# Three orders in a transformer tower: causal tiles a row later, SwiGLU's product turned round, six ring slots in top-k attention

## The chip, the cores and the metric

One core of one Trainium2 chip runs the whole program. The metric is the device time of one execution in microseconds; lower is better. Before the change three runs took 2066.61, 2067.34 and 2067.94 us.

## What is computed

Four sequences of 1024 tokens with 64 features go through five layers, all in fp32: a gated token mix (A), relative-position attention (B), causal attention with RoPE and a SwiGLU mixture of experts (C and M), top-k cosine attention (D), and a GELU mixture of experts (E). The change touches C, M and D:

```python
scores = jnp.where(causal, q @ k.T / sqrt(HD), -1e30)           # C, 4 heads of 16
y = softmax(scores) @ v
for e in range(8):                                              # M, 8 experts, 2 chosen per token
    hh = silu(flat @ w1[e].T) * (flat @ w3[e].T)
    out = out + weights[:, e:e + 1] * (hh @ w2[e].T)
topk_vals, topk_inds = jax.lax.top_k(cos_sim, 64)               # D
attn = softmax(zeros.at[..., topk_inds].set(topk_vals)) @ value
```

## The kernel before

The program is written by hand for each engine: every engine has its own in-order list of instructions, and semaphores tie the lists together. A loop over the four sequences runs stages B, C, M, D, E one after another; the A stage of the next sequence is woven into D and E. Products in fp32 precision are made of two matmuls, one with a rounded "hi" part and one with the "lo" rest.

**PSUM.** There are eight banks of 128 x 512: `S[0]` and `S[1]` are two banks each (scores, or in M the gate product in the first half and the up product in the second), `R[0]` and `R[1]` are one bank each (the ring of transposed tiles, or in M the gates spread over the rows), `C[0]` and `C[1]` collect the context or the experts' sum.

**Attention (class `Attend`).** A step list made by `attend_steps` gives the order for all engines. A step "S" is a row of 128 queries: TensorE makes its scores (in C by `scores_c`, L1207 and L1210), VectorE takes the row maximum (`row_max`, L1635), ScalarE the exp (L1398, issued one "S" step later). Two banks hold scores, so the scores of row n+2 wait for the exp of row n. Four rows are a group. A step "T" turns one 128 x 512 tile of the group before: four transposes on TensorE (L835) into a ring slot, ScalarE copies it rounded (`take_hi`, L862), VectorE subtracts (`take_lo`, L868). With two slots the transposes of a tile wait for the `take_lo` of the tile before the last (`wait_slot`). A step "AV" multiplies a tile into the context (L850 hi, L853 lo); it is put into the list when three tiles (`SPLIT`) are waiting, before the next tile, or after a score row. In C row n has (n mod 8 + 1) x 128 columns, so groups have four tiles and eight tiles in turn, and eight rows are one head. The tiles of a group are spread over the four rows that follow it, the first ones right after the first row.

In D all "S" steps come first. Then VectorE searches the threshold of the 64 largest, masks the rows (`only_chosen`, L2093; five before the tiles and three between them), ScalarE takes the exp (`sparse_exp`, L1554, four before the tiles and four between them), and 16 tiles follow. After the search TensorE's one-element product in `S[0]` is read by VectorE before any mask.

**SwiGLU (M).** 12 blocks of expert rows times two halves of the tokens are 24 blocks n. TensorE's `gate_and_up` makes the block's gate and up products (four matmuls, L1066 and L1067) in `S[n % 2]`; ScalarE takes silu of the gate half (L1506); `spread` (L1243) puts the gate weights in `R[n % 2]`; VectorE multiplies silu by the spread gate into `gated` (L1956) and that by the up half into `hidden` (L1961); ScalarE copies `hidden` rounded (`hidden_hi`, through `copy`, L1385), GpSimd subtracts (`hidden_lo`, L991), and TensorE's `down` (L1251, L1255) multiplies both parts, three blocks later. `hidden_hi` of block n writes a buffer that `down` of block n-3 reads, so it waits for that. TensorE's round n is: spread n+1, down n-3, gate and up n+2. ScalarE's round n is: silu n, `hidden_hi` n-1. Before the loop two blocks of gate and up are made; then, while VectorE works out the gates (L1935 to L1949), filler matmuls (`keep_busy`, L1112) run; the gates are turned (L1238), copied (L1385) and split (`gates_lo`, L1721), and the first spread follows.

Of the kernel before, what the change touches and what calls it, by code (L numbers as in the profile page):

```python
# [89 lines left out]
def attend_steps(groups, last_chunk, fix=False, prep=False, flush=False):  # L90

    steps = []
    for hh in range(H if prep else 0):
        steps += [("P", hh, k) for k in range(PREP)] + ([] if hh else [("V", 0, 0)])
    waiting = []  # L100

    def product():
        if len(waiting) == SPLIT:
            steps.append(("AV",) + waiting.pop(0))

    late = []

    def transpose(t):
        product()
        steps.append(("T",) + t)  # L110
        waiting.append(t)

    for g in range(groups + 1):
        todo = [(g - 1, j) for j in range(last_chunk(g - 1) + 1)] if g else []
        for a in range(4):
            if g < groups:
                steps.append(("S", 4 * g + a, 0))
                if fix:
                    steps.append(("F", 4 * g + a, 0))
                product()  # L120
            while late:
                transpose(late.pop(0))
            if g == groups and a == 0 and flush:
                steps += [("AV",) + t for t in waiting]
                waiting.clear()
            due = todo[len(todo) * a // 4:len(todo) * (a + 1) // 4]
            if fix and len(due) > 1:
                late.append(due.pop())
            for t in due:
                transpose(t)  # L130
    for t in late:
        transpose(t)
    return steps + [("AV",) + t for t in waiting]
# [5 lines left out]
def build(nc, t, out):  # L139
    with ExitStack() as ctx:  # L140
# [604 lines left out]
        class Attend:  # L745


            def __init__(self, name, groups, causal=False, prep=False):
                self.name, self.groups, self.causal = name, groups, causal
                self.scores_read = "scores_used" if name == "D" else "probs"  # L750
                self.steps = attend_steps(groups, lambda g: 4 * (g % 2) + 3 if causal else NC - 1, name == "B", prep, name != "D")
                if name == "D":
                    self.steps.sort(key=lambda s: s[0] != "S")
                self.t_at = {s[1:]: i for i, s in enumerate(x for x in self.steps if x[0] == "T")}

                self.ring = [s for s in self.steps if s[0] in "TF"]
                self.slot = {s: k for k, s in enumerate(self.ring)}

                self.wide = [s for s in self.steps if s[0] in "SP" and (s[0], s[2]) != ("P", 2)]
                self.turn = {s: k for k, s in enumerate(self.wide)}  # L760
# [8 lines left out]
            def wait_slot(self, eng, k):  # L769

                if k < 2:
                    return
                kind, x, j = self.ring[k - 2]
                if kind == "T":
                    eng.wait_ge(self.s("lo"), self.t_at[(x, j)] + 1)
                else:
                    eng.wait_ge(self.s("fixed"), 2 * x + 2)

# [25 lines left out]
            def tensor(self, pe, scores, values, fix=None, prepare=None, make_values=None, after_scores=None, tail=None):  # L804
                for kind, x, j in self.steps:
# [23 lines left out]
                    elif kind == "T":  # L829
                        k, w = self.slot[(kind, x, j)], self.width(x, j)  # L830
                        self.wait_slot(pe, k)
                        for a in range(w // P, 4):
                            if j == 0:
                                pe.wait_ge(self.s("probs"), 4 * x + a + 1)
                            ins = nc.tensor.transpose(R[k % 2][:, chunk(a)], probs[:, x % 2, a, chunk(j)], ident[:])  # L835
# [21 lines left out]
            def take_hi(self, act, x, j):  # L857
# [4 lines left out]
                nc.scalar.activation(probsT[:, 0, m % SPLIT, w:HALF], R[k % 2][:, w:HALF], ACT.Copy)\  # L862
                    .then_inc(self.s("hi"), 1)

            def take_lo(self, dve, x, j):
                m, k, w = self.t_at[(x, j)], self.slot[("T", x, j)], self.width(x, j)
                dve.wait_ge(self.s("hi"), m + 1)
                nc.vector.tensor_tensor(probsT[:, 1, m % SPLIT, w:HALF], R[k % 2][:, w:HALF],  # L868
# [10 lines left out]
        for seq in range(B):  # L879
            AD.woven = more = seq < B - 1  # L880
            by_vector_rows = BY_VECTOR[more]
            with nc.Block() as block:  # L882
# [167 lines left out]
                def _(pe):  # L1050
# [215 lines left out]
                    def gate_and_up(n):  # L1266
                        if n >= 2:
                            pe.wait_ge(sem("M_hidden"), n - 1)
# [9 lines left out]
                    keep_busy(4)  # L1278
                    pe.wait_ge(sem("M_gates_lo"), 2)
                    spread("M", 0, 0, 0)  # L1280
                    for n in range(2 * NQ + SPLIT):
                        m = n + 1
                        if m < 2 * NQ:
                            if m >= 2:
                                pe.wait_ge(sem("M_gated"), m - 1)
# [3 lines left out]
                        if n + 2 < 2 * NQ:  # L1289
                            gate_and_up(n + 2)  # L1290
# [90 lines left out]
                def _(act):  # L1381
# [119 lines left out]
                    for n in range(2 * NQ + 1):  # L1501
# [5 lines left out]
                        if n == 0:  # L1507
                            gates_hi("M")
                        else:
                            hidden_hi("M", n - 1)  # L1510
# [79 lines left out]
                def _(dve):  # L1590
# [358 lines left out]
                    v.tensor_tensor(gates[:], gates[:], e_bcast(gs[:, 0]), ALU.mult).then_inc(sem("M_gates"), 1)  # L1949
                    gates_lo("M")  # L1950
                    for n in range(2 * NQ):
                        dve.wait_ge(sem("M_silu"), n + 1)
                        dve.wait_ge(sem("M_spread_gate"), n + 1)
                        if n >= 3:
                            dve.wait_ge(sem("M_hidden"), n - 2)
                        v.tensor_tensor(gated[:, n % 3, :], activated[:, n % 3, :], R[n % 2][:], ALU.mult)\  # L1956
                            .then_inc(sem("M_gated"), 1)
                        dve.wait_ge(sem("M_gated"), n + 1)
                        dve.wait_ge(sem("M_up"), n + 1)
                        hidden_free("M", n)  # L1960
                        v.tensor_tensor(hidden[:, n % 3, :], gated[:, n % 3, :], S[n % 2][:, half(1)], ALU.mult)\  # L1961
                            .then_inc(sem("M_hidden"), 1)
                    step(v.tensor_tensor(h[:], h[:], f_tok[:], ALU.add))
# [338 lines left out]
```

## Time and profile before

| | |
|---|---|
| median of three runs | 2067.34 us (2066.61 to 2067.94) |
| the profiled execution | 2063.43 us, its span 2061.6 us |
| TensorE matmul | 1576.3 us busy, 76% of the span |
| VectorE | 1582.4 us, 77% |
| ScalarE | 1171.6 us, 57% |
| GpSimd | 453.0 us, 22% |
| mean granted TensorE clock | 0.859 of full speed |

The profile is of one execution. PE is TensorE, DVE is VectorE, ACT is ScalarE, POOL is GpSimd. An engine's busy share is an average over stages that have different limits, so it says little about one stage. Timeline rows give the start, the duration, the engine, the line and what was read and written; a bracket at the end tells how long the engine was idle just before and which instruction ended that. Tiles go by the names under which their memory was first declared: `probs` is also SwiGLU's `activated`, `gated` and `hidden`, and `v_d` also its gate rows. Matmuls are pipelined: one of 512 columns takes 0.39 us from start to end, but the next starts 0.23 us after it at the upper clock.

### The profile page before, as it was taken

What the parts mean: (1) busy time and instruction counts of PE and PEld (TensorE: products, weight loads), DVE (VectorE), ACT (ScalarE), POOL (GpSimd) and SP (SyncE); (2) the same over time, 40 slices, a digit from 0 to 9 for tenths busy, and PEclk for the clock granted to TensorE, in tenths of its full rate; (3) what the DMA queues carried; (4) which work ended last, traced back from release to release, by engine and by line L of the source; (5) the groups of instructions that cost most, each with busy time, mean ns of one, the idle gap of its engine ahead of it and who ended that gap; (6) DMA issues with size and microseconds to landing.
All of it is one profiled execution on the core that took longest, in us unless ns stands there. A gap on an engine that the chain in (4) does not pass through costs nothing. (4 is left out here: it accounts for less than half of the span.)

```text
span 2061.6 us, 22718 instructions
## 1 busy us (share of the span) xinstructions
PE 1576.3 (76%) x7528; PEld 1148.0 (56%) x7528; DVE 1582.4 (77%) x2716; ACT 1171.6 (57%) x2066; POOL 453.0 (22%) x334
## 2 busy tenths in 40 slices
PE   4579878874879978884687988888387897887077
PEld 2368656633557856651556865664255785665055
DVE  5389776887578977779667988778867897767966
ACT  3147474575636737456474755556655673745647
POOL 5220101500440000331063000060134201024106
PEclk9799888897889979877798997898798997988579
DMA  7340200021032110003005120002202402001000
GB/s 282 111 119 11 93 1 26 21 92 42 6 84 65 35 67 1 26 21 123 11 6 122 31 97 0 26 3 71 73 9 53 99 11 92 1 1 62 0 11 6
DMA packets 33848, 103.57 MB, mean 50 GB/s; under 512 B 9114, under 2 KB 17628, under 8 KB 30253
## 3 DMA queue, kind: packets, MB, share of 16 engines
q1 hardware_dynamic: 32672, 99.07, 15.7%
q10 hardware_dynamic: 1053, 3.01, 0.4%
q8 instruction: 59, 0.97, 0.2%
q14 instruction: 64, 0.52, 0.1%
HBM read 67.27 MB, written 9.31 MB: 37 GB/s over the span
## 5 line engine op out<-in xcount | busy, mean ns | idle before, releaser
L868 DVE TENSOR_TENSOR probsT<-ring,probsT 128x512 fp32r<-128x512 f32 (+3 forms) x512 | 323.2, 637 | 97.0 <-ACT probsT L862 95.9
L862 ACT ACTIVATE probsT<-ring 128x512 fp32r<-128x512 f32 (+3 forms) x512 | 284.5, 558 | 181.5 <-PE ring L835 180.0
L835 PE MATMUL ring<-columns_sb,probs 128*128 128x128 f32 x1856 | 314.0, 287 | 64.7 <-ACT probs L1554 32.3
L835 PEld LDWEIGHTS ring<-columns_sb,probs 128*128 128x128 f32 x1856 | 232.4, 146 | 149.0 <-DVE probsT L868 51.9
L991 POOL TENSOR_TENSOR probsT<-probs,probsT 128x512 fp32r<-128x512 f32 x192 | 250.1, 1303 | 203.8 <-ACT probsT L1385 197.0
L1398 ACT ACTIVATE probs<-scores,nmax 128x1024 f32<-128x1024 f32 (+7 forms) x256 | 236.7, 925 | 59.0 <-DVE nmax L1635 58.8
L1635 DVE TENSOR_REDUCE nmax<-scores 128x1 f32<-128x1024 f32 (+7 forms) x256 | 252.3, 987 | 12.0 <-PE scores L1210 6.3
L513 POOL TENSOR_TENSOR st<-st,exponents 128x8 f32<-128x8 f32 (+2 forms) x36 | 53.9, 1501 | 759.2 <-DVE st L1916 359.6
L850 PE MATMUL context<-probsT,v_pad 128*128 128x512 f32 x448 | 199.8, 446 | 0.0
L1385 ACT ACTIVATE probsT<-probs 128x512 fp32r<-128x512 f32 x224 | 141.5, 632 | 76.4 <-PE context L1255 47.2
L853 PE MATMUL context<-probsT,v_pad 128*128 128x512 f32 x448 | 171.5, 383 | 5.9 <-DVE probsT L868 5.9
L1066 PE MATMUL scores<-rounded,region 128*128 128x512 f32 x320 | 138.8, 434 | 9.8 <-DVE probs L1961 6.1
L1067 PE MATMUL scores<-rounded,region 128*128 128x512 f32 x320 | 134.6, 421 | 0.0
L2161 DVE TENSOR_TENSOR probs<-probs,ring 128x512 f32<-128x512 f32 x128 | 86.6, 683 | 48.1 <-PE ring L1243 40.6
L1251 PE MATMUL context<-probsT,region 128*128 128x512 f32 x224 | 97.1, 434 | 20.7 <-POOL probsT L991 19.6
L1536 ACT ACTIVATE unread<-probs,cut 128x1024 f16<-128x1024 f32 x76 | 86.3, 1136 | 32.2 <-DVE cut L2045 25.7
L1207 PE MATMUL scores<-q_late,q 128*128 128x512 f32 (+1 forms) x192 | 75.3, 452 | 32.4 <-ACT probs L1398 24.2
L853 PEld LDWEIGHTS context<-probsT,v_pad 128*128 128x128 f32 x448 | 87.2, 195 | 11.6 <-DVE probsT L868 11.5
L1255 PE MATMUL context<-probsT,region 128*128 128x512 f32 x224 | 90.7, 405 | 0.0
L850 PEld LDWEIGHTS context<-probsT,v_pad 128*128 128x128 f32 x448 | 88.5, 198 | 1.8 <-ACT probsT L862 0.8
L1320 PE MATMUL scores<-exponents,cut 128*1 128x1 f32 x8 | 0.8, 163 | 113.3 <-DVE cut L2087 113.3
L1575 ACT ACTIVATE probs<-scores,columns_sb 128x512 f32<-128x512 f32 x128 | 86.8, 678 | 0.1
(411 smaller groups left out, 3594.0 us busy)
## 6 DMA issues: line engine op xcount, KB each, us to landing
region<-kept_m_hi SPq DMA_DIRECT2D x4, 2304.0 KB, 11.7
region<-kept_e_hi SPq DMA_DIRECT2D x4, 2048.0 KB, 9.3
region<-kept_m_lo SPq DMA_DIRECT2D x4, 1536.0 KB, 6.6
a_gate<-in_gateT SPq DMA_DIRECT2D x12, 512.0 KB, 3.5
halves<-in_gateT SPq DMA_DIRECT2D x12, 512.0 KB, 4.5
q_late<-q SPq DMA_DIRECT2D x16, 256.0 KB, 4.1
region<-kept_e_lo SPq DMA_DIRECT2D x4, 1024.0 KB, 4.8
region<-region SPq DMA_DIRECT2D x12, 256.0 KB, 4.5
```

The lines of the kernel that those rows point to most:

```text
L835: ins = nc.tensor.transpose(R[k % 2][:, chunk(a)], probs[:, x % 2, a, chunk(j)], ident[:])
L850: nc.tensor.matmul(C[x % 2][:, w:HALF], values(x, j), probsT[:, 0, m % SPLIT, w:HALF], start=(x < 2 and j == 0), stop=False, skip_group_ch ...
L853: nc.tensor.matmul(C[x % 2][:, w:HALF], values(x, j), probsT[:, 1, m % SPLIT, w:HALF], start=False, stop=(x >= self.groups - 2 and j == last),
L862: nc.scalar.activation(probsT[:, 0, m % SPLIT, w:HALF], R[k % 2][:, w:HALF], ACT.Copy)\
L868: nc.vector.tensor_tensor(probsT[:, 1, m % SPLIT, w:HALF], R[k % 2][:, w:HALF], f(probsT[:, 0, m % SPLIT, w:HALF]), ALU.subtract).then_inc ...
L991: nc.gpsimd.tensor_tensor(probsT[:, 1, n % SPLIT, :], hidden[:, n % 3, :], f(probsT[:, 0, n % SPLIT, :]), ALU.subtract)\
L1066: mm(bank, hi, x_stack[:, half(j)], start=True, stop=False)
L1067: return mm(bank, lo, x_stack[:, half(j)], start=False, stop=True)
L1251: mm(C[j][:], weights[:, q, :], probsT[:, 0, m % SPLIT, :], start=(q == 0), stop=False, skip_group_check=True)
L1385: return fn(dst, src, ACT.Copy)
L1398: fn(probs[:, g % 2, a, 0:w], att.bank("S", x, 0)[:, 0:w], ACT.Exp, bias=nmax[:, x:x + 1], accum_out=rsum[:, x:x + 1])\
L1635: v.tensor_reduce(nmax[:, n:n + 1], att.bank("S", n, 0)[:, 0:width], X, ALU.max, negate=True)\
```

## The change

It has three parts.

1. In causal attention each group's tiles start one row later: after the group's first row no tile comes, the kept tiles follow the next row's scores, and the last tile goes behind the first row of the next group. For a group of eight the new order of tiles behind the rows is none, 3, 2, 2, then 1 behind the next group's first row; for a group of four none, 2, 1, none, then 1. For the last group nothing changes.
2. In SwiGLU VectorE multiplies silu by the up product first (`silu_by_up` into `gated`) and that by the spread gate second (`hidden`). This frees `S[n % 2]` before the gates are known, so four blocks of gate and up are made ahead instead of two; the third and fourth take the place of four filler matmuls. In the loop TensorE's round n is: spread n+1, down n-3, gate and up n+4. ScalarE's round n is: silu n, `hidden_hi` n-2. VectorE's is: `hidden` n, `silu_by_up` n+2.
3. In top-k attention the tiles go through six ring slots: `R[0]`, `R[1]` and the four score banks.

```diff
-def attend_steps(groups, last_chunk, fix=False, prep=False, flush=False):
+def attend_steps(groups, last_chunk, fix=False, prep=False, flush=False, lag=False):
...
+            if lag and g < groups:
+                kept_back = len(due) if a == 0 else int(len(due) > 1 or a == 3)
+                late += due[len(due) - kept_back:]
+                due = due[:len(due) - kept_back]
             for t in due:
                 transpose(t)
...
-                self.steps = attend_steps(groups, lambda g: 4 * (g % 2) + 3 if causal else NC - 1, name == "B", prep, name != "D")
+                self.steps = attend_steps(groups, lambda g: 4 * (g % 2) + 3 if causal else NC - 1, name == "B", prep, name != "D", causal)
...
+                self.slots = [R[0][:], R[1][:]] + ([S[k // 2][:, half(k % 2)] for k in range(4)] if name == "D" else [])
...
-                if k < 2:
+                if k < len(self.slots):
                     return
-                kind, x, j = self.ring[k - 2]
+                kind, x, j = self.ring[k - len(self.slots)]
...
+            def slot_of(self, k):
+
+                return self.slots[k % len(self.slots)]
...
-                            ins = nc.tensor.transpose(R[k % 2][:, chunk(a)], probs[:, x % 2, a, chunk(j)], ident[:])
+                            ins = nc.tensor.transpose(self.slot_of(k)[:, chunk(a)], probs[:, x % 2, a, chunk(j)], ident[:])
...
                     def gate_and_up(n):
                         if n >= 2:
-                            pe.wait_ge(sem("M_hidden"), n - 1)
+                            pe.wait_ge(sem("M_gated"), n - 1)
...
                     spread_gates("M")
-                    keep_busy(4)
+                    gate_and_up(2)
+                    gate_and_up(3)
                     pe.wait_ge(sem("M_gates_lo"), 2)
                     spread("M", 0, 0, 0)
                     for n in range(2 * NQ + SPLIT):
                         m = n + 1
                         if m < 2 * NQ:
                             if m >= 2:
-                                pe.wait_ge(sem("M_gated"), m - 1)
+                                pe.wait_ge(sem("M_hidden"), m - 1)
                             spread("M", m, m % NQ, m // NQ)
                         if n >= SPLIT:
                             down("M", n - SPLIT, NQ, m_down)
-                        if n + 2 < 2 * NQ:
-                            gate_and_up(n + 2)
+                        if n + 4 < 2 * NQ:
+                            gate_and_up(n + 4)
...
-                    for n in range(2 * NQ + 1):
+                    for n in range(2 * NQ + 2):
                         if n < 2 * NQ:
                             act.wait_ge(sem("M_gate"), n + 1)
                             if n >= 3:
                                 act.wait_ge(sem("M_gated"), n - 2)
                             fn(activated[:, n % 3, :], S[n % 2][:, half(0)], ACT.Silu).then_inc(sem("M_silu"), 1)
-                        if n == 0:
+                        if n == 1:
                             gates_hi("M")
-                        else:
-                            hidden_hi("M", n - 1)
+                        elif n:
+                            hidden_hi("M", n - 2)
...
+                    def silu_by_up(n):
+
+                        dve.wait_ge(sem("M_silu"), n + 1)
+                        dve.wait_ge(sem("M_up"), n + 1)
+                        if n >= 3:
+                            dve.wait_ge(sem("M_hidden"), n - 2)
+                        v.tensor_tensor(gated[:, n % 3, :], activated[:, n % 3, :], S[n % 2][:, half(1)], ALU.mult)\
+                            .then_inc(sem("M_gated"), 1)
+
+                    silu_by_up(0)
+                    silu_by_up(1)
                     gates_lo("M")
                     for n in range(2 * NQ):
-                        dve.wait_ge(sem("M_silu"), n + 1)
+                        dve.wait_ge(sem("M_gated"), n + 1)
                         dve.wait_ge(sem("M_spread_gate"), n + 1)
...
                         hidden_free("M", n)
-                        v.tensor_tensor(hidden[:, n % 3, :], gated[:, n % 3, :], S[n % 2][:, half(1)], ALU.mult)\
+                        v.tensor_tensor(hidden[:, n % 3, :], gated[:, n % 3, :], R[n % 2][:], ALU.mult)\
                             .then_inc(sem("M_hidden"), 1)
+                        if n + 2 < 2 * NQ:
+                            silu_by_up(n + 2)
```

`take_hi` and `take_lo` read their tile from `slot_of(k)` as the transposes write it.

## Rows read from the trace of the kernel before

**Rows 1.** Windows of causal, swiglu, top-k: length, PE, PEld, DVE, ACT, POOL busy, PEclk, DMA.
```profile
776.00:816.00 40.00, 34.65 (x218) 25.51 (x216) 32.04 (x56) 31.16 (x76) 0.00 (x0) 1.00 0.00 1
859.00:888.00 29.00, 29.00 (x126) 23.32 (x125) 24.39 (x36) 19.76 (x36) 22.91 (x18) 1.00 0.00 1
998.70:1006.50 7.80, 7.70 (x46) 5.46 (x46) 4.74 (x7) 4.50 (x8) 0.00 (x0) 1.00 0.22 69
```

**Rows 2.** Waits of the whole run: who waited for whom, us in total, times, longest.
```profile
ACT probsT L1385 <- PE context L1255: 47.2, 90, 0.7
```

**Rows 3.** Timeline of one steady swiglu round, sequence 1.
```profile
876.11 0.39 PE L1255 MATMUL context<-probsT,region 128*128 128x512 f32 x1
...
876.35 0.40 PE L1066 MATMUL scores<-rounded,region 128*128 128x512 f32 x1
...
876.61 0.64 ACT L1385 ACTIVATE probsT<-probs 128x512 fp32r<-128x512 f32 x1 [0.52 <-PE context L1255]
...
877.14 0.58 ACT L1506 ACTIVATE probs<-scores 128x512 f32<-128x512 f32 x1
...
877.75 0.39 PE L1255 MATMUL context<-probsT,region 128*128 128x512 f32 x1
...
877.77 0.69 DVE L1956 TENSOR_TENSOR probs<-probs,ring 128x512 f32<-128x512 f32 x1 [0.22 <-ACT probs L1506]
877.98 0.40 PE L1066 MATMUL scores<-rounded,region 128*128 128x512 f32 x1
```

**Rows 4.** Timeline of swiglu's start, sequence 1.
```profile
848.54 1.04 PE L1238 MATMUL context<-columns_sb,gates 128*8 128x128 f32 x8 [1.54 <-DVE gates L1949]
...
850.24 1.28 DVE L1721 TENSOR_TENSOR v_d<-context,v_d 8x512 fp32r<-8x512 f32 x2 [1.75 <-ACT v_d L1385]
...
851.57 0.73 PE L1243 MATMUL ring<-v_d,m_gate_rows 128*128 128x512 f32 x2 [1.05 <-DVE v_d L1721]
...
857.68 0.40 PE L1243 MATMUL ring<-v_d,m_gate_rows 128*128 128x512 f32 x1
```

**Rows 5.** Timeline of swiglu's end, sequence 1.
```profile
890.38 2.95 POOL L991 TENSOR_TENSOR probsT<-probs,probsT 128x512 fp32r<-128x512 f32 x2 [0.34 <-ACT probsT L1385]
...
893.38 0.79 PE L1251 MATMUL context<-probsT,region 128*128 128x512 f32 x1 [0.94 <-POOL probsT L991]
```

**Rows 6.** Timeline of one causal head, from row 15's maximum to row 23's, sequence 1.
```profile
786.44 1.23 DVE L1635 TENSOR_REDUCE nmax<-scores 128x1 f32<-128x1024 f32 x1
...
787.78 0.28 DVE L1635 TENSOR_REDUCE nmax<-scores 128x1 f32<-128x128 f32 x1
...
788.96 0.33 PE L835 MATMUL ring<-columns_sb,probs 128*128 128x128 f32 x1 [0.66 <-ACT probs L1398]
...
789.72 0.36 PE L1207 MATMUL scores<-q_late,q 128*128 128x256 f32 x1
...
789.96 1.37 DVE L868 TENSOR_TENSOR probsT<-ring,probsT 128x512 fp32r<-128x512 f32 x2 [1.89 <-ACT probsT L862]
...
791.24 0.41 DVE L1635 TENSOR_REDUCE nmax<-scores 128x1 f32<-128x256 f32 x1
...
796.46 0.81 DVE L1635 TENSOR_REDUCE nmax<-scores 128x1 f32<-128x640 f32 x1
...
801.41 1.23 DVE L1635 TENSOR_REDUCE nmax<-scores 128x1 f32<-128x1024 f32 x1
```

**Rows 7.** Timeline of top-k's tiles, sequence 1.
```profile
992.87 0.69 DVE L868 TENSOR_TENSOR probsT<-ring,probsT 128x512 fp32r<-128x512 f32 x1 [0.75 <-ACT probsT L862]
...
998.70 0.33 PE L835 MATMUL ring<-columns_sb,probs 128*128 128x128 f32 x1 [0.35 <-ACT probs L1554]
...
1002.08 0.40 PE L853 MATMUL context<-probsT,v_d 128*128 128x512 f32 x1
...
1002.51 0.66 PE L835 MATMUL ring<-columns_sb,probs 128*128 128x128 f32 x4
...
1005.55 0.60 PE L835 MATMUL ring<-columns_sb,probs 128*128 128x128 f32 x4
```

More of the change, by code:

```diff
@@ L861, in take_hi @@
                     act.wait_ge(self.s("products"), m - SPLIT + 1)
-                nc.scalar.activation(probsT[:, 0, m % SPLIT, w:HALF], R[k % 2][:, w:HALF], ACT.Copy)\
+                nc.scalar.activation(probsT[:, 0, m % SPLIT, w:HALF], self.slot_of(k)[:, w:HALF], ACT.Copy)\
                     .then_inc(self.s("hi"), 1)
@@ L867, in take_lo @@
                 dve.wait_ge(self.s("hi"), m + 1)
-                nc.vector.tensor_tensor(probsT[:, 1, m % SPLIT, w:HALF], R[k % 2][:, w:HALF],
+                nc.vector.tensor_tensor(probsT[:, 1, m % SPLIT, w:HALF], self.slot_of(k)[:, w:HALF],
                                         f(probsT[:, 0, m % SPLIT, w:HALF]), ALU.subtract).then_inc(self.s("lo"), 1)
@@ L1949, in _ @@
                     v.tensor_tensor(gates[:], gates[:], e_bcast(gs[:, 0]), ALU.mult).then_inc(sem("M_gates"), 1)
+                    def silu_by_up(n):
[7 more added lines that the diff above has]
+                    silu_by_up(1)
                     gates_lo("M")
                     for n in range(2 * NQ):
-                        dve.wait_ge(sem("M_silu"), n + 1)
+                        dve.wait_ge(sem("M_gated"), n + 1)
                         dve.wait_ge(sem("M_spread_gate"), n + 1)
[L1954 to L1959, printed above, removed]
                         hidden_free("M", n)
-                        v.tensor_tensor(hidden[:, n % 3, :], gated[:, n % 3, :], S[n % 2][:, half(1)], ALU.mult)\
+                        v.tensor_tensor(hidden[:, n % 3, :], gated[:, n % 3, :], R[n % 2][:], ALU.mult)\
                             .then_inc(sem("M_hidden"), 1)
+                        if n + 2 < 2 * NQ:
+                            silu_by_up(n + 2)
                     step(v.tensor_tensor(h[:], h[:], f_tok[:], ALU.add))
```

## The prediction, made before the changed kernel was run

> **What bounds the kernel now.** I read the page first: one long run of stages, four sequences after one another, TensorE and VectorE both busy three quarters of the span. No engine bounds the whole, so a gain or a loss is read from the stage in which it lies. The windows view gives one stretch from each of the three stages that the change touches, sequence 1 of 0 to 3 [rows 1]: in swiglu TensorE is busy for all of 29.00 us, in causal attention for 34.65 of 40.00 with VectorE at 32.04 and ScalarE at 31.16, in the last third of top-k attention for 7.70 of 7.80. The granted clock is 1.00 in each, the upper level of 2.4 GHz. So swiglu is bound by TensorE's issue, top-k's end nearly so, and causal attention by no engine but by chains of waits. The waits view [rows 2] shows the one that decides below: ScalarE's rounded copy of the hidden rows (`hidden_hi`, L1385) waits 90 times for the down product (L1255), 47.2 us in all. The timelines then give durations and gaps [rows 3 to 7].
>
> The sum is made against the profiled execution, 2063.43 us (span 2061.6 us). The median of the three runs is 2067.34 us, 3.9 us more; I add the sum to the median. About 0.2%, 4.1 us, is what a measurement of this kernel can tell from no change.
>
> **Swiglu, steady rounds.** A round of TensorE is seven matmuls (spread, two down, four gate and up), 1.63 us from spread to spread; the first gate matmul, at 876.35 and again at 877.98, comes 0.24 us after the second down matmul [rows 3]. The old order has slack: the gate and up matmuls of round n fill expert block n+2 and wait for `hidden` n, two rounds behind. The new order fills block n+4 and waits for `gated` n+2, which needs silu n+2. ScalarE runs in order, and silu n+3 now stands behind `hidden_hi` n, which waits for the down product of block n-3, issued in round n. So between that product's end in round n and the gate matmuls of round n+1 stand three instructions: from 876.50 (876.11 + 0.39) to the copy's start 0.11, copy to silu 0.53, silu 0.58, to VectorE 0.05, product 0.69, back to TensorE 0.05 as between the other engines: 2.01 us [rows 3]. Unhindered, TensorE would be at those matmuls 877.98 - 876.50 = 1.48 us after. It stalls 0.53. A stalled round has its down product earlier: its end comes 1.79 us after the previous gate start (876.35 to 877.75 + 0.39). So two rounds take 1.79 + 2.01 = 3.80 instead of 3.27 us: 1.90 a round, +0.27. This holds in rounds 4 to 19, 16 of 24: **+4.3 us**. Behind the waiting matmuls stand the next spread and down product; ScalarE's next copy waits for that product, which closes the loop. No DMA and nothing of GpSimd's or SP's queue is moved.
>
> **Swiglu, start.** After the gates TensorE turns them (848.54), runs four filler matmuls and then stands idle 1.05 us until `gates_lo` ends at 851.52 [rows 4]. The new blocks 2 and 3, eight matmuls of 0.233, end near 851.2 in the same gap; their waits, two `silu_by_up` products of 0.69 after 848.5, end at 849.8, before `gates_lo` starts at 850.24. ScalarE's silu 1, now ahead of the gates' copy, runs long before it. So all these cost nothing, and 1.87 us of matmuls are out of the loop. Round 3 begins at 857.68 [rows 4]; placing the same durations in the new order gives about 857.2. Together **-2.35 us**.
>
> **Swiglu, end.** In the old order the last down product starts at 893.38, held by GpSimd's lows, two in 2.95 us [rows 5]. In the new one the last gate and up fill comes at about 888.1, but block 20's rounded copy starts only 1.9 us later, and after its 0.64 four lows of at least 1.30 follow on GpSimd: the last down starts near 895.9. The loss to the end is thus 2.5, so the tail adds **+0.55**. Swiglu: **+2.5 us a sequence**. Bounds: with every gap between the engines struck out the chain is 0.53 + 0.58 + 0.69 = 1.80, and the stage loses 0.9; with another 0.2 in it, the stage loses 4.1. I take the value with the gaps of the rows, which this very chain shows.
>
> A stop of half a microsecond every second round may also touch the clock. In the causal stretch TensorE idles 5.35 of 40.00 us in short gaps and the granted clock stays 1.00 [rows 1]; I count no clock loss. The Trainium skill says otherwise (TensorE: Matmul & The Clock Gate, section "A second HAM failure mode: psum-queue depth-cycling"): a kernel that cycles through PSUM and lets TensorE idle briefly between groups can swing between the two clock levels. By that rule swiglu would be the slow rival below; no trace here shows it for such gaps.
>
> **Causal attention.** The score product of row n+2 waits for the exp of row n, whose bank it reuses, and the first tile of a group waits for the exp of that group's last row: the same exp at a group's end. In the old order, from the end of row 15's maximum (786.44 + 1.23 = 787.67), exp is done at 1.24 us, the last piece of the first tile is at 788.96, and its low at 789.96, VectorE idle 1.89 [rows 6]. In the new order score 17 goes first (0.24 issue, 789.72 to 789.96), then a waiting context product (estimated 0.43 for 384 columns, from 0.47 for two matmuls of 512), then all four pieces of the tile instead of the last (0.60 in the row at 1005.55 against 0.33, 0.27 more) [rows 6, 7]: the first low is 0.94 us late, at 3.23 after the maximum. Three tiles follow in one go, each second one waiting for a ring slot, so the delay is not made up: transposes 0.66, the copy with its gaps 0.67 (789.29 to 789.96), the low 0.69 and 0.05 back are 2.07 us for two tiles. What comes earlier is row 17's maximum (0.41, of which 0.08 overlaps the next), in the idle time. By row 20's maximum (796.46) I find 0.57 left. In the group of four tiles row 21's maximum now comes ahead of the first tile, but two tiles in one row hold exp 21 back on ScalarE by as much: 5.4 us from maximum 20 to maximum 23 either way. An eight-row period, 14.97 us from 786.44 to 801.41, becomes about 15.5. Three such periods, and +0.1 for the first head, whose TensorE starts cold: **+1.6 us a sequence**. After the last row both orders are the same. I bound it by -0.8 (each period gains 0.3, under half of the 0.73 of the causal rival below) and +2.8 (the whole 0.94 stays each time).
>
> **Top-k attention.** A transpose no longer waits for the low of the tile before the last. In the last eight tiles a transpose starts at 1002.51 where TensorE was free at 1002.08 + 0.23 = 1002.31: 0.20 every second tile, 0.7 over the 6.85 us from 998.70 to 1005.55 [rows 7]. In the first eight VectorE runs lows and three masks almost without a break, except 0.75 before the low at 992.87 [rows 7]; that break came from the slot wait and mostly goes, and the exp of row 7, for which 998.70 waits, comes 1.0 earlier with it. **-1.7 us a sequence**; bounds -0.9 (the 0.7 and only 0.2 of VectorE's break) and -2.1 (the break and every gap around it gone). The four added slots cost nothing: the score banks have been read before the first transpose, by VectorE's check.
>
> **Sum.** +2.5 + 1.6 - 1.7 = +2.4 us a sequence, times four, +9.6: 2067.34 + 9.6 = **2076.9 us**. On the profiled execution's own time it would be 2073.0.
>
> **The rivals.**
> Causal order pays (faster): row 17's maximum (0.33) and, of 0.20 each, row 16's and the smallest tile's low fill 0.73 of the 1.89 us stall, and the first low is no later than before [rows 6]. It speaks for it that VectorE is the busiest after TensorE there; against it, that score and context product stand in front of the tile on TensorE. It decides whether the low starts by 2.3 us after the maximum. -2.2 a sequence instead of +1.6: -1.4 with the other parts, -5.6 in all, 2061.7. Chance 0.10.
> No stall in swiglu: the down product frees the copy early enough, and the start's 2.35 stays. -2.35 + 1.6 - 1.7, times four, -9.8: 2057.5. The wait of 0.52, 90 times [rows 2, 3], speaks against. Chance 0.07.
> Causal order neutral: its 1.6 is 0, +0.8 a sequence, +3.2, 2070.5. Chance 0.17.
> The six slots do nothing, as VectorE or the down chain holds the tiles anyway: +4.1 a sequence, 2083.7. The 0.20 gaps speak against. Chance 0.08.
> The clock falls to 1.2 GHz in swiglu: seven matmuls take 3.27 instead of 1.63 us, 1.37 more than the stalled round, 16 rounds, four times: +88, 2165. The causal stretch's 1.00 speaks against. Chance 0.04.
>
> **How the numbers follow.** The forecast has 0.54. Faster is the first two, 0.17; within 0.2% is the neutral case and the forecast's low edge, 0.19; slower is the rest, 0.64. The range takes in the causal rival at the low end and the six-slot rival at the high end, 2061 to 2085; the no-stall and clock cases lie outside. The forecast's own range, with any one term at its bound, is 2067 (causal at -0.8) to 2083 (swiglu at +4.1).
>
> **What would show it.** Spread to spread in swiglu should alternate near 1.6 and 2.2 us, and the gate matmuls (L1066) should wait for VectorE's product of silu and up, some 8 times a sequence. Row 15's to row 23's maximum should be near 15.5 us. Top-k transposes should not wait for L868, and from 998.70's counterpart to the last tile should be 6.1 us. I am wrong if the swiglu round stays at 1.63 us or the causal period falls below 14.97.

## The result, and the profile after

The changed kernel takes 2089.11 us (median of four runs) against 2067.10 us of before in the same comparison: ratio 1.0119, 95% interval 1.0092 to 1.0145, so it is slower by 22 us. The forecast was slower, 2076.9 us, with a range that ended at 2085: the sign is right, the size is less than half. The profiled execution took 2086.77 us, its span 2085.0 us, 23.4 us above that of before.

**Where it lies.** VectorE issues some instructions once in each sequence (the last step of RoPE ahead of the causal rows, the first normalising step behind them, the product that ends the gates, the first product of top-k's head, the reading of the search's result, the reciprocal behind the context). The time between two of them is the length of a stage. Over the four sequences, in us against before:

| | causal (C) | swiglu, gates to top-k's head (M) | top-k tiles (D) | all else | span |
|---|---|---|---|---|---|
| forecast | +6.4 | +10.0 | -6.8 | 0 | +9.6 |
| measured in the trace | +11.9 | +17.2 | -7.4 | +1.8 | +23.4 |

**Swiglu.** Timeline of two rounds of sequence 1 in the changed kernel, TensorE's spread (L1252) to spread:

```profile
864.74 0.39 PE L1252 MATMUL ring<-v_d,m_gate_rows 128*128 128x512 f32 x1
...
865.20 0.40 PE L1264 MATMUL context<-probsT,region 128*128 128x512 f32 x1
...
865.69 0.63 ACT L1395 ACTIVATE probsT<-probs 128x512 fp32r<-128x512 f32 x1 [1.48 <-PE context L1264]
...
866.23 0.58 ACT L1516 ACTIVATE probs<-scores 128x512 f32<-128x512 f32 x1
...
866.36 0.39 PE L1252 MATMUL ring<-v_d,m_gate_rows 128*128 128x512 f32 x1
...
866.84 0.69 DVE L1967 TENSOR_TENSOR probs<-probs,scores 128x512 f32<-128x512 f32 x1 [0.93 <-ACT probs L1516]
...
867.59 0.50 PE L1075 MATMUL scores<-rounded,region 128*128 128x512 f32 x1 [0.37 <-DVE probs L1967]
...
867.92 0.40 PE L1076 MATMUL scores<-rounded,region 128*128 128x512 f32 x1
...
868.62 0.39 PE L1252 MATMUL ring<-v_d,m_gate_rows 128*128 128x512 f32 x1
...
869.09 0.39 PE L1264 MATMUL context<-probsT,region 128*128 128x512 f32 x1
...
869.32 0.40 PE L1075 MATMUL scores<-rounded,region 128*128 128x512 f32 x1
```

One round is 1.62 us (864.74 to 866.36), the next 2.26 (to 868.62), 3.88 for the two; before it was 1.63 every time [rows 3]. The chain reads down the rows: the down product ends at 865.60, the rounded copy (L1395) starts at 865.69, silu (L1516) only behind it, then VectorE's product (L1967), then the gate matmul (L1075) at 867.59. The waits view of the whole run names the same two places:

```profile
ACT probsT L1395 <- PE context L1264: 69.1, 85, 1.5
...
PE scores L1075 <- DVE probs L1967: 15.4, 36, 1.2
```

The copy's wait grew from 47.2 to 69.1 us [rows 2]. TensorE's 36 waits are two at the start of each sequence and then eight in the rounds, in the third sequence only four: its later rounds take 1.92 to 1.96 us each, with the stop spread over both rounds of a pair, and two of them still take 3.88. The end of the stage, where the last gate and up block is followed by the copy of block 20 and GpSimd's last four subtractions (a subtraction that leaves the "lo" part is called a low from here on):

```profile
896.51 0.40 PE L1075 MATMUL scores<-rounded,region 128*128 128x512 f32 x1
...
898.38 0.63 ACT L1395 ACTIVATE probsT<-probs 128x512 fp32r<-128x512 f32 x1 [0.50 <-PE context L1264]
...
899.09 5.77 POOL L1000 TENSOR_TENSOR probsT<-probs,probsT 128x512 fp32r<-128x512 f32 x4 [0.33 <-ACT probsT L1395]
...
904.92 0.79 PE L1260 MATMUL context<-probsT,region 128*128 128x512 f32 x1 [0.42 <-POOL probsT L1000]
```

**Causal.** Windows from row 7's maximum to row 15's, to row 23's, to row 31's (sequence 1), and of swiglu's steady rounds; columns as in [rows 1], the granted clock third from the end:

```profile
776.29:791.88 15.59, 12.93 (x82) 9.52 (x80) 11.80 (x22) 11.70 (x29) 0.00 (x0) 1.00 0.01 2
791.88:808.39 16.51, 14.35 (x82) 10.98 (x80) 11.81 (x21) 11.69 (x29) 0.00 (x0) 0.90 0.00 1
808.39:825.34 16.95, 14.78 (x85) 11.61 (x84) 12.28 (x23) 12.20 (x29) 0.00 (x0) 0.90 0.00 0
866.00:896.00 30.00, 27.16 (x109) 19.06 (x108) 19.86 (x31) 17.56 (x32) 20.11 (x16) 1.00 0.00 1
```

At a clock of 1.00 the eight-row period is 15.59 us (forecast 15.5; 14.97 before [rows 6]), in the last head 16.06 (15.26 before). But in seven of the twelve periods the clock is 0.90, and they take 16.45 to 16.51, in the last head 16.93 to 16.96. That fall was in no part of the forecast. In swiglu, where it was a rival, the clock stays at 1.00. The timeline shows the two heads; first the one that keeps its clock, then the one that loses it:

```profile
776.29 1.22 DVE L1645 TENSOR_REDUCE nmax<-scores 128x1 f32<-128x1024 f32 x1
...
779.50 0.60 PE L844 MATMUL ring<-columns_sb,probs 128*128 128x128 f32 x4
...
780.76 1.37 DVE L877 TENSOR_TENSOR probsT<-ring,probsT 128x512 fp32r<-128x512 f32 x2 [1.05 <-ACT probsT L871]
...
786.95 0.81 DVE L1645 TENSOR_REDUCE nmax<-scores 128x1 f32<-128x640 f32 x1
...
791.88 1.21 DVE L1645 TENSOR_REDUCE nmax<-scores 128x1 f32<-128x1024 f32 x1
...
792.81 0.33 PE L1216 MATMUL scores<-q_late,q 128*128 128x128 f32 x1 [0.65 <-ACT probs L1408]
...
793.05 0.28 PE L844 MATMUL ring<-columns_sb,probs 128*128 128x128 f32 x1
...
794.38 0.42 PE L1216 MATMUL scores<-q_late,q 128*128 128x256 f32 x1 [1.05 <-ACT probs L1408]
...
795.49 1.05 PE L844 MATMUL ring<-columns_sb,probs 128*128 128x128 f32 x4
...
797.21 0.69 DVE L877 TENSOR_TENSOR probsT<-ring,probsT 128x512 fp32r<-128x512 f32 x1 [1.81 <-ACT probsT L871]
```

The first low starts 3.25 us after the end of the maximum (780.76 - 777.51), as forecast (3.23). In the second head TensorE stands 0.65 and 1.05 us, then a tile's four transposes take 1.05 us instead of 0.60, at the lower level of 1.2 GHz (granted clock 0.50 from 794.8 to 797.8), and the low comes 4.12 after the maximum (797.21 - 793.09): the 0.87 more are those of the period.

**Top-k.** Transposes of the second group's first tile and of its last two (sequence 1):

```profile
1008.79 0.33 PE L844 MATMUL scores<-columns_sb,probs 128*128 128x128 f32 x1 [1.24 <-ACT probs L1564]
...
1013.93 0.60 PE L844 MATMUL scores<-columns_sb,probs 128*128 128x128 f32 x4
...
1014.83 0.60 PE L844 MATMUL scores<-columns_sb,probs 128*128 128x128 f32 x4
```

From 1008.79 to the last tile it is 6.04 us instead of 6.85 [rows 7], one tile every 0.90, and no transpose there waits for a low.

### The profile page after: what moved, and what is told of

Same layout as the page of the kernel before. It is cut to its first block and busy times, and to the rows that moved or that the text cites. A ratio compares the mean times of both kernels' runs of the same rounds, so it can differ in the third digit from the quotient of the medians.

```text
span 2085.0 us, 22686 instructions
## 1 busy us (share of the span) xinstructions
PE 1590.9 (76%) x7512; PEld 1154.4 (55%) x7512; DVE 1573.8 (75%) x2716; ACT 1168.7 (56%) x2066; POOL 452.4 (22%) x334
## 5 line engine op out<-in xcount | busy, mean ns | idle before, releaser
L877 DVE TENSOR_TENSOR probsT<-ring,probsT 128x512 fp32r<-128x512 f32 (+1 forms) x472 | 294.0, 632 | 90.3 <-ACT probsT L871 89.3
L871 ACT ACTIVATE probsT<-ring 128x512 fp32r<-128x512 f32 (+1 forms) x472 | 259.7, 554 | 172.2 <-PE ring L844 171.3
L844 PE MATMUL ring<-columns_sb,probs 128*128 128x128 f32 x1696 | 284.5, 288 | 50.7 <-ACT probs L1564 30.6
L844 PEld LDWEIGHTS ring<-columns_sb,probs 128*128 128x128 f32 x1696 | 216.1, 147 | 113.8 <-ACT probs L1564 34.5
L859 PE MATMUL context<-probsT,v_pad 128*128 128x512 f32 x448 | 201.2, 449 | 0.4
L1395 ACT ACTIVATE probsT<-probs 128x512 fp32r<-128x512 f32 x224 | 141.0, 630 | 98.9 <-PE context L1264 69.1
L1075 PE MATMUL scores<-rounded,region 128*128 128x512 f32 x320 | 141.9, 443 | 19.4 <-DVE probs L1967 15.4
L1260 PE MATMUL context<-probsT,region 128*128 128x512 f32 x224 | 97.9, 437 | 23.2 <-POOL probsT L1000 22.1
L1967 DVE TENSOR_TENSOR probs<-probs,scores 128x512 f32<-128x512 f32 x96 | 65.5, 686 | 46.7 <-ACT probs L1516 46.7
L1075 PEld LDWEIGHTS scores<-rounded,region 128*128 128x128 f32 x320 | 64.1, 200 | 57.8 <-DVE probs L1967 41.3
L859 PEld LDWEIGHTS context<-probsT,v_pad 128*128 128x128 f32 x448 | 89.1, 199 | 3.0 <-ACT probsT L871 1.9
```

The source lines that it names most:

```text
L844: ins = nc.tensor.transpose(self.slot_of(k)[:, chunk(a)], probs[:, x % 2, a, chunk(j)], ident[:])
L859: nc.tensor.matmul(C[x % 2][:, w:HALF], values(x, j), probsT[:, 0, m % SPLIT, w:HALF], start=(x < 2 and j == 0), stop=False, skip_group_ch ...
L871: nc.scalar.activation(probsT[:, 0, m % SPLIT, w:HALF], self.slot_of(k)[:, w:HALF], ACT.Copy)\
L877: nc.vector.tensor_tensor(probsT[:, 1, m % SPLIT, w:HALF], self.slot_of(k)[:, w:HALF], f(probsT[:, 0, m % SPLIT, w:HALF]), ALU.subtract).t ...
L1075: mm(bank, hi, x_stack[:, half(j)], start=True, stop=False)
L1260: mm(C[j][:], weights[:, q, :], probsT[:, 0, m % SPLIT, :], start=(q == 0), stop=False, skip_group_check=True)
```

## The experiments

Eleven kernels. The times are medians; a ratio is against runs of the kernel before on the same chip. Before itself gave 2058 to 2072 us in these comparisons, so the stages of a profile tell more than a difference of 5 us in a total. "All else" differed from before by -5 to +9 us, though no kernel changes anything there. A stage's own length moves too: the end of C, behind the last row's maximum, takes 12.2 us or, at a clock of 0.87, some 13.5 (once 14.8, at 0.77, in e10). It took the longer time in three sequences of before, one of the changed kernel, two of e1 and all four of e3, so 3 us in the column C need not be the edit's.

| label | us | ratio (95%) | C, M, D, all else in the trace |
|---|---|---|---|
| e1_swiglu | 2084.3 | 1.0098 (1.0071 to 1.0125) | -1.9, +17.6, -0.1, +1.9 |
| e2_causal | 2086.6 | 1.0098 (1.0075 to 1.0120) | +14.7, +1.8, -0.1, +6.6 |
| e3_slots | 2057.0 | 0.9952 (0.9936 to 0.9967) | 0.0, -1.9, -7.8, +5.0 |
| e4_silu_ahead | 2063.0 | 0.9994 (0.9976 to 1.0013) | +12.6, -2.0, -7.7, -4.9 |
| e5_head_filled | 2064.0 | 1.0002 (0.9987 to 1.0016) | +4.1, -2.6, -7.9, +6.6 |
| e6_lag_mid | 2062.3 | 0.9987 (0.9973 to 1.0001) | -5.0, -0.3, -0.4, -0.1 |
| e7_lag_first | 2066.9 | 1.0002 (0.9989 to 1.0015) | +2.8, -2.1, +0.1, -2.2 |
| e8_slots_ahead | 2052.5 | 0.9945 (0.9928 to 0.9963) | -2.6, -2.9, -8.0, -0.4 |
| e9_best | 2052.8 | 0.9941 (0.9928 to 0.9954) | -4.0, -3.2, -8.0, +5.0 |
| e10_after_filled | 2087.5 | 1.0110 (1.0093 to 1.0126) | +6.7, +17.5, -7.7, +9.4 |
| e11_no_carry | 2071.8 | 1.0020 (1.0004 to 1.0036) | +4.6, +0.4, -0.1, +3.5 |

**Each part alone.** Part 2, part 1, part 3 of the change, the others as before. Against the changed kernel, the first has both of these edits, the second the lower one and SwiGLU's lines undone, the third the upper one and SwiGLU's lines undone:

```diff
-                self.steps = attend_steps(groups, lambda g: 4 * (g % 2) + 3 if causal else NC - 1, name == "B", prep, name != "D", causal)
+                self.steps = attend_steps(groups, lambda g: 4 * (g % 2) + 3 if causal else NC - 1, name == "B", prep, name != "D")
...
-                self.slots = [R[0][:], R[1][:]] + ([S[k // 2][:, half(k % 2)] for k in range(4)] if name == "D" else [])
+                self.slots = [R[0][:], R[1][:]]
```

> Part 2 alone: SwiGLU's new order, causal tiles and ring slots as before. Theory A (the loss per part is what the two traces show, and the parts do not act on one another): swiglu's rounds alternate 1.63 and 2.25 us, the stage ends 4.2 us later in each sequence, four times +17, about 2084 us. Theory B (the forecast's price, the rest of the loss comes from the parts together): rounds of 1.90, +2.5 a sequence, about 2077 us.

> Part 1 alone: causal tiles a row later, the rest as before. Theory A: at a granted clock of 1.00 an eight-row period is 15.6 us instead of 14.97, and in about half of the periods the clock falls after the head's gap and makes it 16.5 to 16.95; in all +3.0 us a sequence, +12, about 2079 us. Theory B (the order alone, no clock): every period 15.6, +2 a sequence, +8, about 2075 us. Theory C (the forecast's price): +1.6, +6.4, about 2074 us.

> Part 3 alone: six ring slots in top-k attention, the rest as before. Theory A: the tiles' stretch is 1.9 us a sequence shorter as in the changed kernel, -7.6, about 2059.5 us. Theory B (the forecast's price): -1.7, -6.8, about 2060.5. Rival (the slots gain only because the other parts move the stages before them): below 0.5 a sequence, 2065 or more.

Swiglu alone costs its +17 (theory A; rounds of 1.63 and 2.25), the slots alone give -7.8 in their stage: both are theirs, whatever the rest does. The causal part alone cost more than any theory said, +19.7 by the medians; 14.7 of that lie in C in its profile, 6.6 in "all else". Windows of its sequence 1:

```profile
777.57:794.13 16.56, 14.56 (x82) 10.98 (x81) 11.82 (x21) 11.71 (x29) 0.00 (x0) 0.90 0.01 1
794.13:810.62 16.49, 14.32 (x82) 11.10 (x80) 11.84 (x22) 11.72 (x29) 0.00 (x0) 0.90 0.00 1
810.62:827.58 16.96, 14.79 (x85) 11.44 (x84) 12.27 (x24) 12.19 (x29) 0.00 (x0) 0.90 0.00 0
```

Here nine of twelve periods ran at 0.90. How many do differs: seven in the profile of the changed kernel, eight in that of the next run, with the same causal order.

**Silu one place further ahead**, on the changed kernel:

```diff
-                    for n in range(2 * NQ + 2):
+                    for n in range(2 * NQ + 3):
...
-                        elif n:
-                            hidden_hi("M", n - 2)
+                        elif n >= 3:
+                            hidden_hi("M", n - 3)
```

> The changed kernel with one thing moved: ScalarE's round is silu n, then the rounded copy of block n-3 instead of n-2, so that silu n+3 stands ahead of the copy that waits for the down product of n-3. Theory A (the stall is this place in ScalarE's order): every round is 1.63 us, the stage 5 us a sequence shorter than in the changed kernel, -20, about 2069 us. Rival 1 (the stall is the wait of gate and up for the product of silu and up, wherever silu stands, as VectorE does two products a round): rounds stay at 1.94 on average, about 2089 us. Rival 2 (the later copy makes GpSimd's lows late, and the down product waits for them): rounds between 1.7 and 1.9, 2073 to 2085 us.

Theory A: M goes from +17.2 to -2.0, 19 us, as expected. The medians differ by 26; the 7 more are in "all else" (+1.8 to -4.9), which the edit does not touch. Timeline of one round:

```profile
874.10 0.39 PE L1252 MATMUL ring<-v_d,m_gate_rows 128*128 128x512 f32 x1
...
874.80 0.40 PE L1075 MATMUL scores<-rounded,region 128*128 128x512 f32 x1
...
875.06 0.64 ACT L1395 ACTIVATE probsT<-probs 128x512 fp32r<-128x512 f32 x1 [0.52 <-PE context L1264]
...
875.74 0.39 PE L1252 MATMUL ring<-v_d,m_gate_rows 128*128 128x512 f32 x1
```

The copy waits its 0.52 us for the down product as before the change, but the silu that TensorE needs is done by then, and the round is 1.64. So the loss in the rounds was the place of one instruction in ScalarE's list; VectorE's two products and GpSimd's lows hold nothing up there. At the end of the stage the lows do:

```profile
892.10 5.77 POOL L1000 TENSOR_TENSOR probsT<-probs,probsT 128x512 fp32r<-128x512 f32 x4 [0.33 <-ACT probsT L1395]
...
897.93 0.80 PE L1260 MATMUL context<-probsT,region 128*128 128x512 f32 x1 [0.67 <-POOL probsT L1000]
```

The last down product (L1260) starts 44.43 us after the product that ends the gates (897.93 - 853.50), where before had 45.12 (893.38 - 848.26). But TensorE has stood 0.67 to 0.94 us for each of the four lows, and behind them its granted clock is 0.50: from there to the end of M it takes 7.61 us, against 6.90 in sequence 1 of e3, whose SwiGLU is that of before. So M is 52.04 us in every sequence, as in two sequences of before (52.03 and 52.08); the -2.0 in the table comes from the other two of before (52.74 and 53.30), and e3 has -1.9 as well. The repaired order takes the loss away and gains nothing over the old one here.

**TensorE kept busy at the causal heads**, first on the kernel of the last run, then on the changed kernel itself; the product is read by no one:

```diff
                     elif kind == "S":
+                        if self.causal and x > NC and x % NC == 1:
+                            for _ in range(4):
+                                fill(x)
                         self.wait_wide(pe, self.turn[(kind, x, j)])
...
+                    def fill_c(n):
+                        hh = n // NC
+                        mm(S[(n - 1) % 2][:, HALF:T], c_queries[hh % 2][:, chunk(0)], c_keys[hh // 2][:, 0:HALF],
+                           start=True, stop=True, skip_group_check=True)
```

> The changed kernel with silu one place further ahead, and with four matmuls of 512 columns more at each of the three later causal heads, just before the score product that waits for the last row's exp, written to columns that no one reads there. Theory A (TensorE's idle microsecond at the head brings the clock down behind it): the granted clock is 1.00 in all periods, which are 15.6, 15.6 and 16.06 us instead of 16.46, 16.46 and 16.06 or 16.95; 1.5 us a sequence less, about 2057 us. Rival (the clock falls for another reason, or the denser rows behind the head bring it down): the same windows at 0.90, the time unchanged or, as the four matmuls push the score product back, up to 3 us longer: 2063 to 2066 us.

> The changed kernel with the four matmuls at each of the three later causal heads and nothing else. Theory A (the clock behind the heads is part of the loss): all periods 15.6, 15.6 and 16.07 us at a clock of 1.00, the sum of them over the four sequences 6 us less than in the changed kernel's profile, about 2083 us. Rival (the clock that is kept at the heads is lost elsewhere, as the total with silu ahead hardly moved): the periods as in A, but the time about 2089 us.

The windows of the first (sequence 1) are those of theory A, and its other nine periods and all twelve of the second kernel are like them:

```profile
770.56:786.15 15.59, 13.98 (x86) 10.17 (x85) 11.81 (x22) 11.65 (x29) 0.00 (x0) 1.00 0.01 2
786.15:801.73 15.58, 13.78 (x86) 10.12 (x84) 11.80 (x22) 11.71 (x29) 0.00 (x0) 1.00 0.00 1
801.73:817.81 16.08, 14.28 (x89) 10.63 (x88) 12.26 (x23) 12.19 (x29) 0.00 (x0) 1.00 0.00 1
```

So the clock comes down behind the head because TensorE stands still there: filled, none of 24 periods lost it. The stops do not decide alone: two heads of the changed kernel with stops of 0.65 and 1.05 us to within 0.01 kept their clock. Yet the totals hardly moved (2063.0 to 2064.0, 2089.1 to 2087.5, where 6 us were expected): in both kernels relative-position attention took some 2 us longer in each of the last two sequences (165.2 to 165.8 instead of 163.4 to 163.7), with low clocks at other places of its start. Over all four sequences that is 3 of the 11 us by which "all else" rose in the first, and 5 of the 8 in the second; the rest lies in stages that differ by as much between any two of these profiles. The rival's forecast of the total came true with theory A's periods. Why the clock falls elsewhere then, and whether it must, stays open.

**Where in a head the causal loss is made.** The causal part alone, for the groups in the middle of a head, then for those at the head, then whole but for the one carried tile:

```diff
-            if lag and g < groups:
+            if lag and g % 2 and g < groups:
```

> Causal part alone, and only for the groups that stand in the middle of a head (rows 4 to 7, 12 to 15, 20 to 23, 28 to 31, with the four tiles of the group before); at a head's first rows the tiles come as before, but for the last tile of the four, which stands behind the head's first row. Theory A (the loss is made at the head, where score 17 and a context product stand ahead of the first tile): periods of 14.97 us at a clock of 1.00, about 2067 us, no change. Theory B (the later tiles cost in every group): periods near 15.3 us, +1 a sequence, about 2071 us.

```diff
-            if lag and g < groups:
+            if lag and g % 2 == 0 and g < groups:
```

> Causal part alone, and only for the groups at the head (rows 8 to 11, 16 to 19, 24 to 27, with the eight tiles of the group before). Theory A (the loss is made at the head): periods as in the whole part, 15.6 us at a clock of 1.00 and 16.5 or more where it falls, about 2079 to 2087 us. Theory B (both kinds of group cost): near 15.3 us, about 2071 us.

```diff
-                kept_back = len(due) if a == 0 else int(len(due) > 1 or a == 3)
+                kept_back = len(due) if a == 0 else int(len(due) > 1 or (a == 3 and g % 2 == 0))
```

> Causal part alone, whole but for one tile: the last tile of the four-tile groups stays ahead of the head's first row, where it was before the change. Theory A (that tile and its copy, carried over the head's first row, make two gaps in TensorE out of one and the low 0.4 us later): one gap of 1.0 us at the head, the first low 2.9 us after the end of the row 15 maximum, periods near 15.1 us at a clock of 1.00, about 2066 to 2069 us. Rival (the later tiles of both kinds of group together cost, wherever that tile is): periods of 15.6 and 16.5 us, 2079 to 2087 us.

One window of each, row 15's to row 23's maximum in sequence 1 (middle, head, without the carried tile):

```profile
785.43:800.12 14.69, 12.91 (x82) 9.36 (x80) 11.85 (x21) 11.68 (x29) 0.00 (x0) 1.00 0.00 1
```

```profile
784.02:799.41 15.39, 12.66 (x81) 9.41 (x81) 11.62 (x21) 11.67 (x29) 0.00 (x0) 1.00 0.00 1
```

```profile
791.16:806.35 15.19, 12.85 (x82) 9.47 (x81) 11.68 (x22) 11.71 (x29) 0.00 (x0) 1.00 0.00 1
```

The later order in the middle of a head gains 0.28 us a period (14.69 against 14.97); neither theory had a gain. At the head it costs 0.42, and the two without the carried tile 0.22: 15.19, near the sum. With the carried tile it is 15.59. The tile costs nothing where the head's tiles come as before (the first of the three kernels carries it too); together with later head tiles it costs 0.40 a period and the falls of the clock: without it none of twelve periods is below 1.00, with everything seven to nine are. With the head groups alone, where TensorE stands once, 0.98 us, ten periods are at 1.00; the other two (16.39 and 16.40) are first heads that lost nothing behind the stop, as the granted clock had been 0.50 since the stage's start and rose 6 us into them. The head in the kernel without the carried tile:

```profile
791.16 1.22 DVE L1644 TENSOR_REDUCE nmax<-scores 128x1 f32<-128x1024 f32 x1
...
792.10 0.33 PE L1216 MATMUL scores<-q_late,q 128*128 128x128 f32 x1 [0.54 <-ACT probs L1407]
...
792.31 0.42 PE L859 MATMUL context<-probsT,v_pad 128*128 128x384 f32 x1
...
793.67 0.38 PE L1216 MATMUL scores<-q_late,q 128*128 128x256 f32 x1 [0.76 <-ACT probs L1407]
...
795.24 1.36 DVE L877 TENSOR_TENSOR probsT<-ring,probsT 128x512 fp32r<-128x512 f32 x2 [0.65 <-ACT probsT L871]
```

A context product (L859) fills part of the wait for row 15's exp; TensorE stands 0.54 and 0.76 us, 1.30 in all, and the low starts 2.86 after the maximum (795.24 - 792.38). With the carried tile only its one transpose fits in, as the context product comes into the list behind score 17: 1.70 us of standing, 3.25 to the low. The expectation of one single gap was wrong, that of the low right; the time, 2071.8, is 3 us above what it said. For the head groups alone both expectations were wrong: no change in the total.

**The parts that gain, together.** The kernel with silu ahead, once without the causal part (the upper edit of the first diff), once with the causal part for the middle groups alone (`g % 2` as above).

> Six ring slots and SwiGLU's new order with silu one place further ahead (the rounded copy of block n-3 behind silu n); causal tiles as before the change. Theory A (the parts do not act on one another): -1.95 a sequence from the slots, -0.5 from swiglu, about -10, 2057 us. Rival (the repaired swiglu gains nothing that lasts, as the last lows of GpSimd set its end): as the slots alone, 2059 us; the two differ by less than such a comparison tells, so the stages' lengths decide.

> Six ring slots, SwiGLU with silu one place further ahead, and the causal order for the groups in the middle of a head alone. Theory A (the parts do not act on one another): the causal periods are 14.70, 14.70 and 15.18 us instead of 14.97, 14.97 and 15.26, 0.6 a sequence, -2.5 on the kernel with slots and silu ahead alone: about 2050 us. Rival (that gain is lost behind the stage): 2052 to 2053 us.

Both beat both kernels: 2052.5 and 2052.8 us, 0.55% and 0.59% below before. Nearly all of that is the slots', which gave 0.48% alone; the three intervals overlap. In e8 the stages do not settle it: M is 2.9 us below before but only 1.0 below e3, whose SwiGLU is the old one, half of theory A's 2.0. So a small gain of the repaired SwiGLU is likely, not shown. In e9 the periods are 14.69, 14.69 and 15.17 as expected, but the total is the rival's and shows nothing of the 2.5 us; "all else" took 5 more in its profile, which is inside what it does in any kernel.

## Why the prediction was wrong, step by step

In the trace the sum is 13.8 us short: swiglu by 7.2, causal by 5.5, "all else" by 1.8, less 0.6 in top-k. Two steps failed. Swiglu's +2.5 us a sequence had the right mechanism and the wrong size; it measured +4.3, beyond its upper bound of 4.1. The causal +1.6 counted no clock loss; it measured +3.0, beyond its upper bound of 2.8, and 1.5 of that is the clock.

**Steady swiglu rounds: mechanism right, mis-sized.** The stall sits where the forecast put it and only that place in ScalarE's order makes it (e4). The chain measures 1.99 us (865.60 to 867.59; forecast 2.01). The term that missed is the next round: 1.79 us from the gate start to the down product's end was taken from a round without a stop; here it is 1.89 (867.59 to 869.48), since the first matmul after the stop is 0.50 long and the next one starts 0.33 behind it, not 0.23. So 3.88 us for two rounds instead of 3.80. The Trainium skill (TensorE: Matmul & The Clock Gate, section "A second HAM failure mode: psum-queue depth-cycling") lets short stops between groups swing the clock; in swiglu's rounds the trace disagrees, 1.00 throughout; at the causal heads, where TensorE stops twice, it agrees in seven of twelve periods, at 0.90.

**Swiglu's start and end: mis-sized.** Round 3 begins 9.15 us after the start of the product that ends the gates (864.74 - 855.59) where 8.94 was forecast. The last four lows were counted at 1.30 each, 5.2; they take 5.77 from end to end: three of 1.27 to 1.29, one of 1.54, and 0.13 between one and the next. The row of before had 2.95 for two [rows 5], one of 1.27 and one of 1.54. Up to the last down product, sequence 1 is 1.7 us later than forecast: 0.2 from the start, 0.9 from the rounds (0.64 of it eight pairs at 0.08) and 0.6 from the lows.

**Causal order: right at full clock, wrong on the clock.** The head's low (3.25, forecast 3.23) and the period at full clock (15.59, forecast 15.5) came as worked out. The last head's took 0.80 more instead of 0.5. "5.4 us either way" in the middle of a head holds in the changed kernel, 5.33 (786.95 + 0.81 to 793.09) against 5.37; behind a head as before, the later tiles would gain 0.28 there (e6). The forecast did not see that the context product stands behind score 17 only through the carried tile (e11). The step that failed is the one not taken: the head was priced by VectorE's stall alone, and the clock was weighed only for swiglu. TensorE's standing there went from 0.66 us just ahead of the first tile's last piece [rows 6] to 0.65 and 1.05, and the clock fell in seven of twelve heads: 7 x 0.87 / 4 = 1.5 us a sequence. Against it the end of the stage was 0.6 shorter, as its own low clock came once in four sequences instead of three times; that is luck, as it came four times in e3 with the old causal order.

**Top-k: right.** -1.9 us a sequence against -1.7, 6.04 us for the last eight tiles against 6.1, and alone as in company (e3).

**The rivals.** None came. The clock rival had the right mechanism at the wrong place and with the wrong size: +88 us in swiglu, some 6 us behind the causal heads.

## What to carry to other kernels

When a producer's work is made earlier on one engine, check every in-order list on the way: a step that waits for the consumer must not stand ahead of the step that feeds the producer. Moving silu by one place was worth 19 us in its stage here, though it only brought the stage back to where it was: GpSimd's last lows, and the lower clock behind them, took the gain. When an order is changed, count for the engine with the clock not only who is late but how long it stands, gap by gap; a head that leaves it nothing to do costs twice, and a large loss can hang on one small tile.

## What the hardware showed beyond the forecast

The first matmul after a stop is 0.50 us long instead of 0.40 and holds up the next by 0.10, at the upper clock (867.59). TensorE's stops of 0.35 us every 3.88 in swiglu left the clock at 1.00, and so did the single stop of 0.98 us at a causal head; stops of 0.65 and 1.05 us a little apart were followed by the lower level in seven to nine heads of twelve, and so were the four stops of 0.50 to 0.94 us at the end of e4's SwiGLU in all four sequences. And a clock kept up in one stage (24 of 24 periods at 1.00) did not shorten the whole by what that stage gained.
